# Sharing the setup of an adaptive-norm block between four engines, and one sum of squares instead of two

## The diff under test

- The gate rows `ga` and `gb`: VectorE made them in five operations a batch half; now ScalarE takes the absolute value and a copy out of PSUM and GpSimd applies maximum, sign and product in three operations on 128x1024. The copy of the bias row goes to ScalarE, the spread of silu(c) to GpSimd.
- The weight batches on VectorE: the group sums and scale of batch h now come ahead of the quantisation of batch h-1, its mask behind it. TensorE turns late batches behind its other work of the step.
- Softplus is begun at step 2 and finished at step 6.
- The power-of-two scale: the first pass multiplies it into the gated product on VectorE; GpSimd scales the up weights slab by slab during that pass, and the second pass waits for all 16 slabs. `find_peaks` comes one step earlier.
- The two sums of squares: GpSimd adds them into one, TensorE makes half of the products with ones, and it makes them behind the second up product of the pass instead of ahead of it.

```diff
@@ -122,6 +122,8 @@
 
         q_s = [batch(as_bf16(hb), 0), sb("q_s1", [P, 3 * 512], bf16)[:, :]]
         NQ = 3 * NGRP
+        groups = lambda v: v.rearrange("p (n g) -> p n g", g=GROUP)
+        scales = lambda h: q_sc[:, h, :].unsqueeze(2).to_broadcast([P, NQ, GROUP])
         q_sum = sb("q_sum", [P, 2, NQ], f32)
         q_sc = sb("q_sc", [P, HM, NQ], bf16)
 
@@ -152,9 +154,9 @@
             "x_in", "x_again", "cond_in", "consts_in", "wmod_in0", "wmod_in1", "win_in", "wout_in", "wg_in",
             "raw_in0", "raw_in1", "raw_in2", "raw_in3",
 
-            "bound_step", "peaks_wide", "peaks_all", "gain_made", "zeroed", "ident_zeroed", "ident_made", "sil_made", "sil_spread", "mod_done", "mod_read", "wsplit_hi", "wsplit_lo",
+            "bound_step", "peaks_wide", "peaks_all", "gain_made", "up_scaled", "row_kept", "zeroed", "ident_zeroed", "ident_made", "sil_made", "sil_spread", "mod_done", "mod_read", "wsplit_hi", "wsplit_lo",
             "exp_made", "sp_step", "sp_made", "brow_done", "brow_kept", "row_made", "raw_cast", "raw_sign", "raw_abs",
-            "q_step", "scale_made", "signed_made", "tern_made", "tern_turned", "tern_kept", "row_step",
+            "q_summed", "q_masked", "q_signed", "scale_made", "signed_made", "tern_made", "tern_turned", "tern_kept", "row_step",
 
             "z1_ready", "t1_done", "t1_free", "h1_hi", "h1_lo", "win_done", "win_free", "xs_hi", "xs_lo",
             "g_done", "g_free",
@@ -167,7 +169,7 @@
             "z2_ready", "t2_done", "t2_free", "h2_hi", "h2_lo", "ln1", "ln2",
 
             "gate_done", "silu_done", "up_done", "hid_ready", "hid_hi", "hid_sq", "hid_lo", "sum_done",
-            "proj_done", "ticked", "ssq_done", "rms", "y_free", "out_added", "x1_stored",
+            "proj_done", "ticked", "sum_whole", "ssq_done", "rms", "y_free", "out_added", "x1_stored",
             "ln1_root", "ln2_root", "rms_root")}
 
 
@@ -336,7 +338,7 @@
                 pe.wait_ge(sg[f"wmod_in{n % 2}"], 16 * (n // 2 + 1))
                 if n in (2, 5):
                     if n == 5:
-                        pe.wait_ge(sg["row_made"], 1)
+                        pe.wait_ge(sg["row_kept"], 1)
                     for b in range(B):
                         for k in range(KD):
                             last = mm(PX[b][:, :], silb[:, k, b, :], wm[n % 2][:, k, :], start=k == 0, stop=k == KD - 1)
@@ -380,7 +382,7 @@
                         if isinstance(i, int) and i == -2:
                             pe.wait_ge(sg["ident_made"], 2)
                         if i_is(i, -2):
-                            pe.wait_ge(sg["row_made"], 2)
+                            pe.wait_ge(sg["row_kept"], 2)
                         pe.wait_ge(sg["z1_ready"], NT * (b + 1))
                     if k >= 2:
                         pe.wait_ge(sg["t1_free"], KD * b + k - 1)
@@ -446,8 +448,11 @@
                         pe.wait_ge(sg["tern_kept"], 3 * HM)
                         pe.wait_ge(sg["mod_done"], 4)
 
-                    if hm == 0 and up and not prev:
-                        pe.wait_ge(sg["gain_made"], 1)
+                    if hm == 0 and up:
+                        if prev:
+                            pe.wait_ge(sg["up_scaled"], HM)
+                        else:
+                            pe.wait_ge(sg["bound_step"], 8)
                     if up:
                         if hm or prev:
                             pe.wait_ge(sg["hid_ready"], HM * c + hm)
@@ -472,16 +477,14 @@
                     last.then_inc(sg["proj_done"], 1)
 
                 def ssq():
-                    pe.wait_ge(sg["sum_done"], SUMS * c)
+                    pe.wait_ge(sg["sum_whole"], c)
 
                     if i_is(i, CHUNKS):
                         pe.wait_ge(sg["rms"], RMS * (CHUNKS - 2) + 1)
                     else:
                         pe.wait_ge(sg["t2_free"], KD * (i + 1))
                     for j in range(NT):
-                        for n in range(2):
-                            last = mm(PX[0][:, j:j + 1], ssum[:, n, j * P:(j + 1) * P], ones[:, :],
-                                      start=n == 0, stop=n == 1)
+                        last = mm(PX[0][:, j:j + 1], ssum[:, 0, j * P:(j + 1) * P], ones[:, :], start=True, stop=True)
                     last.then_inc(sg["ssq_done"], 1)
 
                 def spread_peaks():
@@ -496,7 +499,8 @@
                             if hm == MOD_SLOT[n]:
                                 modulation(n)
                     h = prep_of(i, hm, QUANTISE)
-                    if h is not None and not a2:
+                    late = a2 or hm >= 12
+                    if h is not None and not late:
                         prep(h)
                     if a2 and hm == 12:
                         w_out(2)
@@ -506,8 +510,6 @@
                         t2(1)
                     if f:
                         gate_up(hm, 0)
-                    if prev and hm == 1:
-                        ssq()
                     if a1 and hm == 12:
                         t1(0)
                         t1(1)
@@ -517,13 +519,17 @@
                     if a1 and hm == 14:
                         gates(0)
                         gates(1)
+                    if i_is(i, -1) and hm == 15:
+                        spread_peaks()
+                    if h is not None and late and not a2:
+                        prep(h)
                     if a2 and hm == 15:
                         t2(2)
                         t2(3)
-                    if i_is(i, -1) and hm == 15:
-                        spread_peaks()
                     if f:
                         gate_up(hm, 1)
+                    if prev and hm == 1:
+                        ssq()
                     if a2 and hm == 11:
                         w_out(0)
                         w_out(1)
@@ -552,8 +558,24 @@
             act.wait_ge(sg["cond_in"], 16 * B)
             A(silc, ct, ACT.Silu).then_inc(sg["sil_made"], 1)
 
+            def keep_row(n, dst):
+
+                act.wait_ge(sg["mod_read"], 3 * n + 3)
+                if n:
+                    act.wait_ge(sg["row_made"], n)
+                for b in range(B):
+                    A(dst[:, b, :], PX[b][:, :], ACT.Abs)
+                    last = A(gw[:, b, :], PX[b][:, :], ACT.Copy)
+                last.then_inc(sg["row_kept"], 1)
+
             def set_up(hm):
-                if hm == 2:
+                if hm == 6:
+                    act.wait_ge(sg["brow_done"], 1)
+                    A(bout_row[:, :], PG[:, :], ACT.Copy).then_inc(sg["brow_kept"], 1)
+                    keep_row(0, ga_row)
+                if hm == 11:
+                    keep_row(1, gb_row)
+                if hm == 3:
                     act.wait_ge(sg["sp_step"], 1)
                     A(spw[:, 2, :], spw[:, 1, :], ACT.Exp, scale=-1.0).then_inc(sg["exp_made"], 1)
                 if hm == 3:
@@ -791,11 +813,6 @@
             V.memset(on1[:, :], 1.0).then_inc(sg["zeroed"], 1)
             V.memset(mhalf[:, :], -0.5).then_inc(sg["zeroed"], 1)
             V.memset(mone[:, :], -1.0).then_inc(sg["zeroed"], 1)
-            dve.wait_ge(sg["sil_made"], 1)
-            for k in range(KD):
-                for b in range(B):
-                    last = V.tensor_copy(silb[:, k, b, :], silc[:, k, b:b + 1].to_broadcast([P, P]))
-            last.then_inc(sg["sil_spread"], 1)
 
             def mod_columns(n):
                 which, dst, add = {0: (0, mod_shift, 0.0), 1: (0, mod_scale, 1.0),
@@ -805,28 +822,14 @@
                                 MOD_BANK[n][:, 0:KD * B], add, XS,
                                 ALU.add, ALU.mult).then_inc(sg["mod_done"], 1)
 
-            def mod_rows(n, dst, step):
-
-                dve.wait_ge(sg["mod_read"], n + 1)
-                w, t = gw[:, 0, :], gw[:, 1, :]
-                for b in range(B):
-                    V.tensor_copy(w, PX[b][:, :]).then_inc(sg["row_step"], 1)
-                    dve.wait_ge(sg["row_step"], step + 1)
-                    V.scalar_tensor_tensor(t, w, -1.0, w, ALU.mult, ALU.max).then_inc(sg["row_step"], 1)
-                    dve.wait_ge(sg["row_step"], step + 2)
-                    V.tensor_scalar(w, w, 0.0, 2.0, ALU.is_ge, ALU.mult).then_inc(sg["row_step"], 1)
-                    V.tensor_scalar(t, t, 0.25, None, ALU.max).then_inc(sg["row_step"], 1)
-                    dve.wait_ge(sg["row_step"], step + 4)
-                    V.scalar_tensor_tensor(dst[:, b, :], w, -1.0, t, ALU.add, ALU.mult).then_inc(sg["row_step"], 1)
-                    step += 5
-                    dve.wait_ge(sg["row_step"], step)
-                V.tensor_scalar(t[:, 0:1], t[:, 0:1], 1.0, None, ALU.mult).then_inc(sg["row_made"], 1)
+            sa, sabs, su, sz, sz2, sp = (spw[:, n, :] for n in range(6))
+
+            def softplus_start():
+                dve.wait_ge(sg["consts_in"], 16 * 6)
+                V.scalar_tensor_tensor(sabs, sa, -1.0, sa, ALU.mult, ALU.max).then_inc(sg["sp_step"], 1)
 
             def softplus():
 
```

(94 more changed lines are left out.)

## The computation

```python
mod = (silu(c) @ wmod).reshape(B, 6, 1, 512)
sa, ca, ga, sb, cb, gb = mod[:, 0], ..., mod[:, 5]
ga = (2 * (ga >= 0) - 1) * maximum(abs(ga), 0.25)      # gb alike
h = layernorm(x) * (1 + ca) + sa
x = x + ga * rglru(h)                                  # W_in, gates, complex scan over time, W_out
h = layernorm(x) * (1 + cb) + sb
gate, up = split(h @ ternary(w_gate_up).T)             # 2048 columns each
u = silu(gate) * up
x = x + gb * (rms_norm(u) @ ternary(w_proj).T)
# ternary: groups of 64 weights, scale = mean |w|, round(w / scale) clipped to -1..1, times scale
```

## Baseline

| | before |
|---|---|
| median of 3 runs | 2064.11 us (2063.2 to 2068.22) |
| the profiled execution, its time and its span | 2066.16 us, 2064.5 us |
| TensorE busy | 1907.9 us (92%) |
| VectorE busy | 1562.0 us (76%) |
| ScalarE busy | 1116.4 us (54%) |
| GpSimd busy | 405.3 us (20%) |

### Its profile

How to read it: one execution, slowest core, us unless ns; L and a number is a source line. 1 busy time by engine, 2 the same in 40 slices (tenths; PEclk the granted TensorE clock), 3 DMA queues, 4 the chain that set the end, 5 groups by cost and what they waited for, 6 DMA issues and landing times.

```text
span 2064.5 us, 27273 instructions
## 1 busy us (share of the span) xinstructions
PE 1907.9 (92%) x9190; PEld 926.2 (45%) x9190; DVE 1562.0 (76%) x2465; ACT 1116.4 (54%) x1754; POOL 405.3 (20%) x425
## 2 busy tenths in 40 slices
PE   6551689999999999999999999999999999999996
PEld 4431334444444444444444444444444444444443
DVE  6859888786969687877879696868778796968532
ACT  5574574737464554647373745546473737455431
POOL 3322302121111112121211111121212111112211
PEclk9665799999999999999999999999999999999998
DMA  6421022332423242424223232323242232323232
GB/s 208 157 67 31 31 67 57 92 62 71 80 83 69 63 91 51 102 51 99 63 68 74 81 71 80 73 65 88 51 101 62 70 72 81 71 61 72 62 72 51
DMA packets 74344, 155.84 MB, mean 75 GB/s; under 512 B 8769, under 2 KB 16961, under 8 KB 74306
## 3 DMA queue, kind: packets, MB, share of 16 engines
q0 software_dynamic: 27136, 83.90, 21.3%
q1 hardware_dynamic: 47170, 71.46, 10.0%
HBM read 54.67 MB, written 33.55 MB: 43 GB/s over the span
## 4 chain that ended last, share of the span: by engine, by line
PE 79%; ACT 5%; DVE 2%; issue 2%; DMA 1%; ACTq 0%; POOL 0%; POOLq 0%; DVEq 0%
PE PU L460 20%; PE PG L460 20%; PE Y L470 20%; PE PX L323 9%; PE PX L400 8%; ACT ev L601 3%; PE PX L483 1%; PE PX L374 1%; ACT ra L643 1%; DMA hid<-sqr 1%; ACT rb L645 1%; DVE rfg L1098 0%; ACT sqr L719 0%; ACT hr L716 0%; DVE q_sum L889 0%
## 5 line engine op out<-in xcount | busy, mean ns | idle before, releaser
L460 PE MATMUL PG<-h,wgu 128*128 128x512 f16 x2048 | 491.7, 380 | 0.4 <-ACT hid L709 0.4
L460 PE MATMUL PU<-h,wgu 128*128 128x512 f16 x2048 | 486.0, 380 | 2.4 <-DVE wgu L962 2.0
L470 PE MATMUL Y<-wpr,hr 128*128 128x512 bf16 x2048 | 486.3, 381 | 0.0
L716 ACT ACTIVATE hr<-hb 128x512 f16<-128x512 f32 x256 | 160.5, 627 | 358.8 <-DVE hb L1152 358.5
L709 ACT ACTIVATE hid<-PG 128x512 f32<-128x512 f32 x256 | 151.6, 592 | 375.2 <-PE PG L460 375.0
L460 PEld LDWEIGHTS PG<-h,wgu 128*128 128x128 bf16 x2048 | 196.8, 98 | 250.0 <-DVE h L1011 23.6
L470 PEld LDWEIGHTS Y<-wpr,hr 128*128 128x128 f16 x2048 | 201.1, 98 | 240.3 <-issue 3.5
L460 PEld LDWEIGHTS PU<-h,wgu 128*128 128x128 bf16 x2048 | 200.7, 99 | 236.3 <-DVE wgu L962 2.9
L1152 DVE TENSOR_TENSOR hb<-PU,hid 128x512 f32<-128x512 f32 x256 | 176.1, 688 | 167.6 <-PE PU L460 166.7
L1307 POOL TENSOR_TENSOR tick<-tick 128x1 f32<-128x1 f32 x128 | 66.5, 519 | 921.6 <-ACT sqr L719 820.3
L1157 DVE TENSOR_TENSOR hr<-hb,hr 128x512 f16<-128x512 f32 x256 | 174.2, 681 | 47.0 <-ACT hr L716 47.0
(11 more groups left out here) (183 smaller groups left out, 2428.3 us busy)
## 6 DMA issues: line engine op xcount, KB each, us to landing
hid<-sqr POOLq DMA_DIRECT2D x128, 512.0 KB, 4.5
z<-in_L_attn_x_dram SPq DMA_DIRECT2D x32, 512.0 KB, 4.0
x1n<-in_L_attn_x_dram SPq DMA_DIRECT2D x32, 512.0 KB, 4.1
out_dram<-x1n SPq DMA_DIRECT2D x32, 512.0 KB, 2.8
sqr<-in_L_ffn_w_gate_up_dram SPq DMA_DIRECT2D x32, 256.0 KB, 3.7
out_dram<-yb POOLq DMA_DIRECT2D x16, 512.0 KB, 5.5
out_dram<-ev POOLq DMA_DIRECT2D x16, 512.0 KB, 7.3
sqr<-in_L_ffn_w_proj_dram SPq DMA_DIRECT2D x16, 256.0 KB, 3.4
```

The lines of the kernel that those rows point to most:

```text
L460: last = mm(bank[:, :], wgu[:, k, up * H + hm * P:up * H + (hm + 1) * P], h2[:, p, k, :], start=k == p == 0, stop=k == KD - 1 and p == 1)
L470: last = mm(Y[j][:, :], hr[:, hm % 4, p, j * P:(j + 1) * P], wpr[:, hm, :], start=hm == p == 0, stop=hm == HM - 1 and p == 1)
L716: A(hr[:, hm % 4, 0, :], hb[:, hm % 2, :], ACT.Copy).then_inc(sg["hid_hi"], 1)
```

## A guess before measuring

VectorE, some GpSimd waits and ScalarE/TensorE order were to bound the setup, TensorE everything from about 290 us. Sum: 2064.1 - 13 - 5 - 2 + 2 = 2046 us, range 2034 to 2059 us.

## On the chip

Change in run time: +0.41%.

The changed kernel takes 2072.45 us (median of 7 runs, 2071.27 to 2076.38) against 2064.11 us before: ratio 1.0041, 95% interval 1.003 to 1.0053, so some 8 us slower. The forecast was 2046 us, faster. The profiled execution spans 2069.6 us (2064.5 us before).

A forecast was written before the change was run, and what follows sets the result against it.

The forecast's parts named there:

- The sums of squares: Steady passes: GpSimd's addition halves TensorE's matmuls, just in time; about 0.85 us a pass, 13 us over 15 passes.
- the longer wait and the fewer products cancel: End of the run: GpSimd's addition and TensorE's halved matmuls were to cancel, so no net change.
- waits for the GpSimd product, 2.7 us each, mostly go: Setup: VectorE's waits for GpSimd's product, 2.7 us each, mostly vanish; much of that turns into other waits.
- the setup's term: Setup: gate rows and product waits leave VectorE, partly replaced by waits for ScalarE and the loads; 5 us saved net.
- ScalarE's next batch now waits for transposes: Setup, behind the input product: ScalarE's next batch waits for transposes that come later; counted within the 5 us net.
- The gate rows: Setup: the gate rows leave VectorE, twice 6 us, counted within the 5 us net gain.
- this position: Setup: the second gate row stands on GpSimd ahead of the layer norm's root; no size of its own.
- The last two slabs: Second pass: GpSimd's last two slabs of up weights may cost about 2 us.
- The end of the setup: End of the setup: the 2.35 us scaling of up weights leaves the chain, where TensorE waited 2.02 us; 2 us saved.

## Looking back

### Why the prediction was wrong

**Main cause.** The kernel became 8 us slower because work given to GpSimd stopped VectorE while both ran, and because new entries stood ahead of urgent ones in in-order queues. By the trace TensorE's first gate product came 9.3 us later in the setup, and GpSimd's scaling of the up weights cost 10.5 us in and just behind the first pass; 2.9 us came back at the end of the setup and 11.8 us from the sums of squares: 9.3 + 10.5 - 2.9 - 11.8 = +5.1 us, the difference of the spans of the two profiled executions (2064.5 and 2069.6 us); the medians differ by 8.3 us. With only VectorE's old order of the setup steps put back the changed kernel took 2064.95 us (8.9 us less by the ratios), with only VectorE's scaling of the up weights put back 2062.08 us (10.8 us less), with both 2054.95 us (18.8 us less). "By the ratios" means: from each kernel's ratio to the kernel before, times 2064 us; such a difference is good to about 3 us either way.

**The sums of squares: right.** One addition on GpSimd, so that TensorE makes half of the products, was forecast to save 0.85 us a pass and 13 us in all, with the addition just in time. A pass became 0.80 us shorter (112.96 to 112.16 us), the addition ended 0.7 us before TensorE's products began, and this part alone, put into the kernel before, made it 2051.83 us, 12.6 us faster. At the end of the run the longer wait and the fewer products cancel, as forecast (wait and products 4.56 and 1.87 us, instead of 3.19 and 3.25 us).

**VectorE's "waits for the GpSimd product, 2.7 us each, mostly go": this step failed, the first part of the setup's term.** Of five waits, 13.3 us in all, one of 4.94 us was left; but what went from the wait column came back inside an instruction. The new order (sums and scale of the next batch ahead of the quantisation of the last) put VectorE's 128x1536 subtraction (two operands in SBUF) beside GpSimd's product, and at seven of the 16 batches it took 3.39 us instead of 0.96 us, 2.43 us each or 17.0 us in all, for 8.4 us no longer waited. With GpSimd's product held back until the subtraction was done, the order being the same, it took 0.96 us again, VectorE's waits came back, and the kernel took 2069.20 us, 5.0 us less by the ratios and 3.3 us by the medians. So a wait for the other engine's result became a longer hold while the other engine ran. In the old order the two also overlapped, but there VectorE's mask was the first to start and kept its length (1.76 us), and GpSimd's product took 4.26 us instead of 3.33 us.
The Trainium skill, SBUF — State Buffer, section "Who interferes with whom", has this as a rule: a VectorE instruction with two SBUF inputs contends with a GpSimd instruction that reads SBUF, and whichever comes first holds the shared port for the whole instruction. For GpSimd's product the trace agrees: 3.39 us beside it, 0.96 us alone, and the 128x1536 sums, with one input, 1.74 to 1.75 us either way. Beside GpSimd's one-input operation of the gate row, which had started first, the same subtraction of the changed kernel was not held:

```profile
71.20 3.64 POOL L1299 TENSOR_SCALAR ra<-ra 128x1024 f32<-128x1024 f32 x1
```

```profile
73.16 0.96 DVE L905 TENSOR_TENSOR hid<-hb,h 128x1536 bf16<-128x1536 bf16 x1
```

There the measurement decides: how long VectorE is held differs with the operation beside it and has to be read from the trace.

**The order of the steps was not priced.** The sums and scale of the next batch, 1.9 us, now stand ahead of each quantisation. TensorE's transposes wait for the quantisation, ScalarE's next cast for the transposes, and the tanh of the gates, from which the rest of the setup follows, stands behind that cast in ScalarE's queue. This happens twice between the input product and the gates: the tanh began at 156.01 us, at 152.81 us with GpSimd held back, and at 148.07 us with the old order (146.17 us before): of 9.8 us, 3.2 us went with the hold, 4.7 us more with the order, and 1.9 us stayed. The forecast knew this chain ("ScalarE's next batch now waits for transposes") but blamed the moved transposes; those remained in the kernel with the old order, whose tanh was only 1.9 us behind the kernel before. The setup's term, forecast as -5 us net, measured +9.3 us.

**The gate rows: off VectorE, but not off the way.** The forecast counted the rows `ga` and `gb` leaving VectorE as a gain. Twice 6 us left VectorE, and the layer norm was applied no sooner (from 107.00 us on, 106.20 us before). On GpSimd the first row takes 4.60, 3.64 and 3.06 us, 11.3 us instead of VectorE's 6.0 us, and the next product behind it kept VectorE waiting 4.94 us:

```profile
80.80 0.96 DVE L903 TENSOR_TENSOR q_s<-q_s,hid 128x1536 bf16<-128x1536 bf16 x1 [4.94 <-POOL q_s L1308]
```

The second row stands ahead of the layer norm's root; with VectorE's old order VectorE waited 6.05 us for the root. With that order and the row moved behind the root the kernel took 2059.65 us instead of 2064.95 us, 4.6 us less by the ratios. The forecast named this position and gave it no number.

**The branch output of the first pass: a term that was missing.** GpSimd scales the up weights in 16 slabs of 128x512 during the first pass, in which VectorE has little room (43.5 of the 50 us from 300 to 350 us in the kernel before). The forecast had no term for it. VectorE's 128x1024 product took 1.54 us instead of 1.23 us, the four normalisations 2.48 instead of 1.92 us, and the gated product with the extra factor 0.75 instead of 0.69 us. VectorE came late with the branch output; TensorE waited 3.0 us for it, and its next 24 products took longer. Before, and then after:

```profile
341.93 5.34 PE L323 MATMUL PX<-wout,xs 128*128 128x512 f16 x24
```

```profile
351.49 7.04 PE L325 MATMUL PX<-wout,xs 128*128 128x512 f16 x24 [2.98 <-DVE yb L1136]
```

The granted clock over these products was 0.76, and 1.00 before. Together this is the 4.6 us. With VectorE scaling the weights, the wait was gone and the product took 1.23 us. That kernel has neither GpSimd's slabs nor the extra factor, and how much each cost was not measured apart; an estimate for the factor from its 16 times 0.06 us is 1 us of VectorE's time.

**The last two slabs, forecast to cost the second pass "about 2 us": mis-sized, 5.9 us.** Timeline of TensorE and GpSimd at the start of the changed kernel's second pass:

```profile
399.03 0.89 POOL L1325 DMA_DIRECT2D hid<-sqr  x1
399.69 3.38 POOL L1334 TENSOR_SCALAR wgu<-wgu,bound 128x512 bf16<-128x512 bf16 x2
```

```profile
403.14 3.31 PE L465 MATMUL PU<-h,wgu 128*128 128x512 f16 x8 [4.05 <-POOL wgu L1334]
```

The slabs stand behind the squares' DMA in GpSimd's queue and take 1.7 us each (of 16, the median is 1.86 us). The forecast's 2 us had no measured slab behind it and nothing for the queue or the clock. The wait is 4.05 us, and after it the up product took 3.31 us instead of 1.89 us: the granted clock from 404 to 412 us was 0.82 of 2.4 GHz, a mean of the two levels, 1.2 and 2.4 GHz; from 380 to 396 us, before the 4.05 us without work, it was 1.00.
The Trainium skill, TensorE: Matmul & The Clock Gate, section "What's actually happening", has 1.2 GHz as the level of an idle engine; the 3.31 us behind the wait agree.

**The end of the setup: right.** Taking VectorE's 2.35 us scaling of the up weights off the way was forecast to save 2 us; the first projection came 2.9 us nearer to the first gate product.

**What stays open.** With the old order and VectorE's scaling of the weights the kernel took 2054.95 us, 3.1 us above the kernel before with only the sums of squares changed, by the medians, and 2.3 us by the ratios, whose intervals overlap. Its trace reaches the first projection at 288.38 us, as the kernel before does (288.40 us), so no loss of the other setup changes is shown. Nor is their gain: moving the second gate row behind the root was worth 4.6 us with the old order, but was not run together with VectorE's scaling.

### What to carry to other kernels

Before work goes to GpSimd, look at what VectorE runs in the same stretch: an operation with two SBUF operands can be held beside it (3.39 us instead of 0.96 us here), and the trace shows that as a long instruction with no wait. Compare the mean duration of each form, by stretch, as well as the waits. In in-order queues price every entry that is put ahead of one that a chain waits for, here 1.9 us of sums, 11 us of a gate row, 3.4 us of slabs; the one part that took work from the engine that was the limit gave what was forecast for it, 12.6 us.

### What the hardware showed that was not expected

- GpSimd's one-input operations here are dearer than its two-input one: on 128x1024 in float32 3.63 us for maximum and factor together, 2.35 us for the product of two tiles (second gate row, with VectorE's old order). The slabs, 512 columns a partition in bfloat16 with a single factor per partition, took 1.86 us (median of 16), and the float32 addition of two 128x512 tiles 1.34 us (median of 16).
- Even a VectorE operation on 4 columns is held: the last step of the layer norm's variance took 2.22 us beside GpSimd's row product, 0.16 us before.

```profile
102.88 2.22 DVE L984 SCALAR_TENSOR_TENSOR nw<-lnt 128x4 f32<-128x4 f32 x1
...
102.73 2.35 POOL L1301 TENSOR_TENSOR gb_row<-gb_row,ra 128x1024 f32<-128x1024 f32 x1
```
